# Two heads' attention scores at a time over 32 rows each, in three banks, with reordered router and feature steps

## The edit

Each score product now contracts over the 32 rows of its own head, straight out of the query and key tiles; the masked copies and the GpSimd work that made them are gone. TensorE makes the scores of two heads in one of four slots (3, 6, 9, 12), alternating between the two heads' rows; heads go round banks 5, 6 and 7. VectorE's maximum and ScalarE's exponential of the two heads follow in the next slot and the one after. `attn_out` swaps its two banks. `exp_route(·, 0)` moves from the end of ScalarE's image into the next image, behind `take_g` 2 and 3. Of the eight feature sums of image t+2, the last two move from the end of VectorE's image into slots 6 and 7 of the next one. The one-time split of the expert weights uses part of the exponentials' tile in place of the masked queries.

```diff
@@ -235,7 +234,7 @@
             raw_slots = [EX[:, i, :, :] for i in range(RAW_SLOTS)]
-            split_slots = [QM[:, 4 * i:4 * i + 4, :].rearrange("p (s c) n -> p s c n", s=2).bitcast(F32R) for i in range(2)]
+            split_slots = [EX[:, RAW_SLOTS + 2 * i:RAW_SLOTS + 2 * i + 2, :, :].bitcast(F32R) for i in range(2)]
             spare = A[:, :, :, :].rearrange("p a b c -> p (a b c)")[:, 0:TT * ROW].rearrange("p (k w) -> p k w", k=TT)
...
@@ -271,12 +270,16 @@
 
-            SCORE_SLOTS = (3, 4, 5, 6, 7, 9, 10, 12)
+            PAIR_SLOTS = (3, 6, 9, 12)
 
 
             SPLITS = (6, 10, 13)
             FEATS = QUARTERS * CH
             G_DVE = (5, 7)
+
+            def head_bank(h):
+                return 5 + h % 3
+
             G_BANKS = (0, 1, 6)
...
@@ -348,8 +351,8 @@
                 load_feats(0, 2, range(2, FEATS))
+                move_splits(range(SPLITS[2], 3 * E6))
                 load_feats(0, 3, range(0, 2))
-                move_splits(range(SPLITS[2], 3 * E6))
                 sp.wait_ge(spare_stored, 16)
...
@@ -606,28 +609,32 @@
 
-                def attn_scores(a, h):
-                    if h == 0:
+                def attn_scores(a, pair):
+
+                    m = 2 * pair // HPC
+                    if pair == 0:
+                        wait(pe, aq_taken, at(a, CH, CH))
                         wait(pe, ak_taken, at(a, CH, CH))
-                    elif h == 1:
+                    else:
+                        wait(pe, as_exped, at(a, HEADS * LH, (2 * pair - 1) * LH))
                         wait(pe, av_taken, at(a, 1, 1))
-                    else:
-                        wait(pe, as_exped, at(a, HEADS * LH, (h - 1) * LH))
-                    wait(pe, qm_ready, at(a, HEADS, h + 1))
                     for i in range(LH):
-                        last = mm(halved(6 + h % 2)[:, i, :], QM[:, h, i * P:(i + 1) * P], K[:, h // HPC, :],
-                                  start=True, stop=True)
-                    last.then_inc(as_made, 1)
+                        for j in range(2):
+                            rows = slice((2 * pair + j) % HPC * D, ((2 * pair + j) % HPC + 1) * D)
+                            ins = mm(halved(head_bank(2 * pair + j))[:, i, :], AQ[rows, m, i * P:(i + 1) * P], K[rows, m, :],
+                                     start=True, stop=True)
+                            if i == LH - 1:
+                                ins.then_inc(as_made, 1)
 
                 def attn_out(a, m):
                     wait(pe, vs_ready, at(a, CH, m + 1))
                     if m == 0:
-                        wait(pe, as_exped, at(a, HEADS * LH, (HEADS - 1) * LH))
+                        wait(pe, as_exped, at(a, HEADS * LH, (HEADS - 2) * LH))
                     else:
                         wait(pe, as_exped, at(a, HEADS * LH, HEADS * LH))
                     for i in range(LH):
                         for j in range(HPC):
-                            last = mm(banks[6 + m][j * D:(j + 1) * D, 0:LOC], VS[:, i, m * HPC + j, :], EX[:, m * HPC + j, i, :],
+                            last = mm(banks[7 - m][j * D:(j + 1) * D, 0:LOC], VS[:, i, m * HPC + j, :], EX[:, m * HPC + j, i, :],
                                       start=(i == 0), stop=(i == LH - 1))
...
@@ -681,7 +688,7 @@
                             if p == 1: attn_v(a)
-                            if p in SCORE_SLOTS: attn_scores(a, SCORE_SLOTS.index(p))
+                            if p in PAIR_SLOTS: attn_scores(a, PAIR_SLOTS.index(p))
                         if ROUTE and p == 1: prefix(r)
...
@@ -841,7 +848,7 @@
                     for i in range(LH):
-                        act.activation(EX[:, h, i, :], halved(6 + h % 2)[:, i, :], ACT.Exp, bias=nmax[:, h, i:i + 1],
+                        act.activation(EX[:, h, i, :], halved(head_bank(h))[:, i, :], ACT.Exp, bias=nmax[:, h, i:i + 1],
                                        accum_out=esum[:, h, i:i + 1]).then_inc(as_exped, 1)
...
@@ -870,6 +877,7 @@
                     if T: take_gs(t, range(2, 4))
+                    if ROUTE: exp_route(r, 0)
                     if T: take_gs(t, range(4, 6))
...
@@ -879,7 +887,8 @@
                             if p == 1: take_attn_k(a)
-                            if p - 1 in SCORE_SLOTS: exp_attn(a, SCORE_SLOTS.index(p - 1))
+                            for j in range(2):
+                                if p - 1 - j in PAIR_SLOTS: exp_attn(a, 2 * PAIR_SLOTS.index(p - 1 - j) + j)
                         if ROUTE and p == 0: exp_route(r, 1)
...
@@ -899,7 +908,6 @@
                         take_router(a)
-                        exp_route(a, 0)
 
...
@@ -1115,7 +1123,7 @@
 
-                    dve.scalar_tensor_tensor(O[:, m, :], GT[:, m, :], 1.0, banks[6 + m][:, 0:LOC],
+                    dve.scalar_tensor_tensor(O[:, m, :], GT[:, m, :], 1.0, banks[7 - m][:, 0:LOC],
                                              ALU.add, ALU.mult).then_inc(ao_taken, 1)
...
@@ -1207,14 +1215,16 @@
                         if T and p == 13: softmax_divide(t, 0)
-                        if B and p - 1 in SCORE_SLOTS: max_attn(a, SCORE_SLOTS.index(p - 1))
+                        for j in range(2):
+                            if B and p - 1 - j in PAIR_SLOTS: max_attn(a, 2 * PAIR_SLOTS.index(p - 1 - j) + j)
                         if T:
                             if p in (5, 9, 13): take_scores(t, (p - 5) // 4)
                         if B and p == 15: scale_v(a, 1)
                         if T:
                             pixel_stats(t, p)
                             if p == 14: take_probs(t, 0)
-                            if not B and p < FEATS: sum_feats(t + 1, range(p, p + 1))
+                            if not B and p < 6: sum_feats(t + 1, range(p, p + 1))
+                            if more and p in (6, 7): sum_feats(t + 1, range(p, p + 1))
                         if B:
...
@@ -1235,17 +1245,17 @@
                         take_probs(t, 1)
-                        if after: sum_feats(t + 2, range(2, 4))
+                        if after: sum_feats(t + 2, range(2, 3))
                         if more: q_low(t + 1)
                     if B:
                         add_attn(a)
                         stats_attn(a)
                     if T:
-                        if after: sum_feats(t + 2, range(4, 5))
+                        if after: sum_feats(t + 2, range(3, 4))
                         if more: take_qs(t + 1, 1)
                     if B: norm_u(a)
                     if T:
-                        if after: sum_feats(t + 2, range(5, FEATS))
+                        if after: sum_feats(t + 2, range(4, 6))
                         if more: take_qs(t + 1, 3)
...
@@ -1342,14 +1352,6 @@
 
-                def mask_q(a):
-
-                    wait(pool, aq_taken, at(a, CH, CH))
-                    wait(pool, as_made, at(a, HEADS, 0))
-                    for h in range(HEADS):
-                        pool.tensor_tensor(QM[:, h, :], AQ[:, h // HPC, :], headmask[:, h % HPC:h % HPC + 1].to_broadcast([P, LOC]),
-                                           ALU.mult).then_inc(qm_ready, 1)
-
                 def h0_parts(t):
...
@@ -1381,7 +1383,6 @@
                     T, B, ROUTE = t is not None, a is not None, r is not None
-                    if B: mask_q(a)
                     if T:
```

More of the change, by code:

```diff
@@ L147, in build @@
         n_ready, n_turned, n_taken = sem("n_ready"), sem("n_turned"), sem("n_taken")
-        aq_made, aq_taken, qm_ready = sem("aq_made"), sem("aq_taken"), sem("q_masked_ready")
+        aq_made, aq_taken = sem("aq_made"), sem("aq_taken")
         ak_made, ak_taken = sem("ak_made"), sem("ak_taken")
@@ L188, in build @@
             pixmask = sb(one, "pixel_token_mask", SH)
-            headmask = sb(one, "head_mask", HPC)
             vcol = sb(one, "vectors_cols", len(VECS), CH)
@@ L208, in build @@
             NT, HT = sb(one, "normed_turned", CH, LOC), sb(one, "h0_turned", CH, LOC)
-            QM, K = sb(one, "q_masked", HEADS, LOC), sb(one, "k", CH, LOC)
+            K = sb(one, "k", CH, LOC)
             V, VS = sb(one, "v", LH, HEADS, D), sb(one, "v_scaled", LH, HEADS, D)
@@ L382, in _ @@
                 sp.wait_ge(split_stored[1], 16 * 9)
-            SETUP_LOADS = 16 * (16 + 4 + len(VECS) + 1 + 2 * CH)
+            SETUP_LOADS = 16 * (15 + 4 + len(VECS) + 1 + 2 * CH)
             @block.tensor
@@ L734, in _ @@
                     (row_w, vecs[KVW, :].partition_broadcast(P)), (row_b, vecs[KVB, :].partition_broadcast(P)),
-                    (pixmask[:, :], masks_in[:, 0:SH]), (headmask[:, :], masks_in[:, SH:SH + HPC]),
+                    (pixmask[:, :], masks_in[:, 0:SH]),
                     (pb_raw, vecs[PB, :].partition_broadcast(P)), (bf_row[:, :], vecs[BFINAL, :].partition_broadcast(P)),
@@ L1100, in max_attn @@
                     wait(dve, as_made, at(a, HEADS, h + 1))
-                    dve.tensor_reduce(nmax[:, h, :], halved(6 + h % 2), AX.X, ALU.max, negate=True).then_inc(as_max, 1)
```

(1 more changed line is left out.)

## The computation

```python
x = features.reshape(b, c, h, s, w, s)                    # b=32, c=256, h=w=16, s=4
reduce_feats = x.mean((3, 5)).reshape(b, c, hw).transpose(0, 2, 1)
...                                                       # pooling by 8-head attention over each token's 16 pixels
q, k, v = jnp.split(normed @ W_qkv.T, 3, axis=-1)         # to_heads: 8 heads, D = 32
gate = jax.nn.sigmoid(to_heads(x @ W_gate.T + b_gate))
scores = jnp.einsum('bhid,bhjd->bhij', q, k) * D ** (-0.5)
attn = jax.nn.softmax(scores, axis=-1)
out = jnp.einsum('bhij,bhid->bhjd', attn, v) * gate
...
expert_logits = jax.nn.softmax(rh @ router_w2 + router_b2, axis=-1)
top_w, top_i = jax.lax.top_k(expert_logits, 2)
...                                                       # three-layer experts, weighted sum, two layer norms
```

## Where the time went without the edit

| | before |
|---|---|
| time, median of 3 | 3060.36 us (3057.97 to 3061.3) |
| profiled execution: time / span | 3060.05 us / 3058.0 us |
| busy: PE / PEld / DVE / ACT / POOL | 2670.3 / 2375.2 / 2186.7 / 1447.9 / 1302.5 us |
| one image in the steady part, start to start of the same transpose (L564) | 75.0 us |
| score products, L618: busy, instructions | 276.6 us, 1024 |
| query masking on POOL, L1350: busy, instructions | 147.5 us, 256 |

### One profiled run, no edit

The page is one execution under the profiler, slowest core; times in us unless marked ns, Lnnn a source line. Parts: engine busy times, 40 slices in busy tenths (PEclk is TensorE's granted clock), DMA queues, the critical chain, the costliest instruction groups (busy, mean ns, idle before and its releaser), DMA issues. The chain is left out here.

```text
span 3058.0 us, 60954 instructions
## 1 busy us (share of the span) xinstructions
PE 2670.3 (87%) x19420; PEld 2375.2 (78%) x19420; DVE 2186.7 (72%) x5313; ACT 1447.9 (47%) x3197; POOL 1302.5 (43%) x1954
## 2 busy tenths in 40 slices
PE   3689999999999999999999999999999994999970
PEld 2678888888888888888888888888888883877860
DVE  4567777777777777777777777777777554777765
ACT  0345444444444444444445545454445432665654
POOL 2344444444444444444444444444444332566565
PEclk9689999999999999999999999999999887999995
DMA  6554444444444444444444444444443302777858
GB/s 206 192 189 139 142 143 142 141 141 142 141 141 138 141 142 142 140 141 142 141 145 144 144 144 138 138 138 138 138 138 124 127 8 86 262 274 268 268 199 335
DMA packets 158413, 484.78 MB, mean 159 GB/s; under 512 B 24224, under 2 KB 63648, under 8 KB 154016
## 3 DMA queue, kind: packets, MB, share of 16 engines
q1 hardware_dynamic: 129744, 438.11, 43.5%
q0 software_dynamic: 13248, 36.72, 3.1%
q10 hardware_dynamic: 15344, 9.00, 1.0%
HBM read 428.69 MB, written 110.76 MB: 176 GB/s over the span
## 5 line engine op out<-in xcount | busy, mean ns | idle before, releaser
L731 ACT ACTIVATE score_weights_or_pooled<-bank 128x512 f32<-128x512 f32 x448 | 348.2, 826 | 419.2 <-PE bank L539 406.5
L509 PE MATMUL bank<-score_weights_or_pooled,x_image 128*128 128x64 f32 x4096 | 518.0, 271 | 3.1 <-DVE h_turned L1042 3.1
L1037 DVE BATCH_NORM_STATS2 bn_pixels<-x_turned 128x6 f32<-128x256 f32 x1024 | 380.4, 416 | 179.6 <-ACT x_turned L731 169.0
L509 PEld LDWEIGHTS bank<-score_weights_or_pooled,x_image 128*128 128x128 f32 x4096 | 503.5, 194 | 3.3 <-DVE h_turned L1042 3.3
L539 PEld LDWEIGHTS bank<-attn_spread,x_turned 128*128 128x128 f32 x4096 | 488.8, 198 | 16.0 <-issue 9.8
L539 PE MATMUL bank<-attn_spread,x_turned 128*128 128x64 f32 x4096 | 493.3, 280 | 0.3 <-POOL attn_spread L1341 0.3
L731 ACT ACTIVATE x_turned<-bank 128x512 f32<-128x512 f32 x512 | 306.3, 598 | 366.6 <-PE bank L498 362.4
L934 DVE TENSOR_REDUCE feats<-feats_pixels 128x64 f32<-128x1024 f32 x248 | 301.6, 1216 | 223.9 <-DMA feats_pixels<-in_x 223.9
L498 PE MATMUL bank<-ident,x_image 128*128 128x128 f32 x2048 | 315.1, 277 | 1.3 <-DVE score_weights_or_pooled L1031 1.3
L498 PEld LDWEIGHTS bank<-ident,x_image 128*128 128x128 f32 x2048 | 254.0, 147 | 36.9 <-issue 8.4
L1341 POOL TENSOR_TENSOR attn_spread<-attn_scaled,pixel_token_mask 128x512 f32<-128x512 f32 x128 | 165.4, 1311 | 274.1 <-DVE attn_scaled L1075 274.1
(11 more groups left out here) (265 smaller groups left out, 5471.8 us busy)
## 6 DMA issues: line engine op xcount, KB each, us to landing
x_image<-in_x SPq DMA_DIRECT2D x128, 1024.0 KB, 5.3
feats_pixels<-in_x SPq DMA_DIRECT2D x248, 512.0 KB, 4.3
layer_weights<-expert_weights_split SPq DMA_DIRECT2D x111, 512.0 KB, 6.1
rows_by_expert<-spare_rows SPq DMA_DIRECT2D x206, 264.0 KB, 4.4
rows<-rows_by_expert SPq DMA_DIRECT2D x37, 528.0 KB, 6.9
sums<-expert_sums SPq DMA_DIRECT2D x8, 2048.0 KB, 23.4
expert_weights_split<-q_masked SPq DMA_DIRECT2D x18, 512.0 KB, 3.0
out_dram<-sums ACTq DMA_DIRECT2D x8, 1024.0 KB, 5.6
```

Of the source, the lines that this page charges most:

```text
L509: last = mm(banks[2 + q % 2][:, (g % GPQ) * SH:(g % GPQ + 1) * SH], pixels(c, g), G[:, c, g * LPG:(g + 1) * LPG, :], start=(c == 0), stop= ...
L731: return act.activation(out, in_, ACT.Copy)
L1037: dve.bn_stats(st[:, 2 * p + j, :], XT[:, 2 * p + j, :]).then_inc(stats_done, 1)
```

## On the chip

Run time went up by 6.3%.

The changed kernel takes 3253.26 us (3246.04 to 3257.53, 4 runs) against 3060.83 us before (3057.97 to 3063.18, 4 runs): a ratio of 1.0627, 95% interval 1.0605 to 1.0648. It is 6.3% slower.

A forecast was written before the change was run, and what follows sets the result against it. TensorE's own work was taken to bound the 16 slots, and waits on ScalarE and VectorE the meeting of images. 3 + 2 - 0.7 = 4.3 us for each of 31 images, 133 us, gave 2927; predicted 2925 us, between 2850 and 2995.

The forecast's parts named there:

- Two heads' scores side by side save 3 us an image: In the 16 slots: a pair on separate rows takes 0.92 us, not 1.84; 3.7 us less per image, counted as 3.
- The meeting of two images gains 2 us, as ScalarE no longer stands at the router's exponential and two sums are out of VectorE's way: Where two images meet: TensorE's 2.84 us wait for score weights should go; less VectorE's new exponential wait, 2 us gained.
- VectorE, with two sums more in the slots, will run nearly full and finish late; 0.7 us off: In the slots: two sums bring VectorE to 27.9 us busy in about 28.5; its lateness takes 0.7 us off the gain.
- The strongest way to slower, row products that do not overlap and a costly wait for the exponential, at 3090 us: Scores and meeting: no overlap, and VectorE's exponential wait costs some 1 us an image more; 3090 us, slower given 0.05.

## Afterwards

### Why the prediction was wrong

The prediction was 2925 us, between 2850 and 2995; the kernel took 3253 us. **The main cause is TensorE's clock: a wait for VectorE of 3.6 us in each image lets the granted clock fall to 0.50, and the pooling behind it then runs at half speed (32 of its instructions take 7.09 us, where they take 3.79 at 1.00).** With the same wait filled with useless products the clock stayed at 1.00 and the kernel took 2990.8 us, 262 us less, in spite of the added work. An image then took 73.2 us against 75.1 before the change, a gain of 1.9 us where 4.3 were forecast; the wait's own length, 3.1 us more than before where 0.7 were counted, makes up the rest.

- *Two heads' scores side by side save 3 us an image*: right. A pair occupies 1.06 us in place of 2 x 0.92, four times 0.78 = 3.1 us. Only 1.31 us arrived as shorter slots; with the feature sums put back, 2.48 us did.
- *The meeting of two images gains 2 us, as ScalarE no longer stands at the router's exponential and two sums are out of VectorE's way*: undersized, and the mechanism is only part of it. It gave 3.17 us; the 2.84 us wait of TensorE fell to 0.37 us, and the clock in the meeting rose from 0.69 to 1.00. But with the exponential and the sums both back in their old places and the pair scores kept, the meeting already gained 2.0 us. There VectorE began its last feature sum 0.5 us ahead of TensorE's projection, where it had begun it 2.1 us behind; that the longer pooling gave it the time is likely, and was not tried. VectorE's new wait for the moved exponential, 2.43 us, is there as forecast.
- *VectorE, with two sums more in the slots, will run nearly full and finish late; 0.7 us off*: this step failed, in two ways. The lateness was undersized: the sum, 27.9 us busy in a stretch of 28.5 (32.03 less the 3 counted would be 29.0), took VectorE's idle time as usable, but it lies in the first three slots, before any maximum can be taken. From there VectorE was busy for 24.9 of the 26.3 us to the last scaling, so TensorE's gain in the slots turned into a wait at their end, 0.49 to 3.60 us. And the lateness was priced as time alone. The wait grew by 3.1 us; the second half of `attn_out` and the pooling behind it, at the clock of 0.50, grew by 8.6 us in the image shown and by 8.1 on average. The kernel before had shown this price already, at the end of its image loop, where the wait for the last scaled values is 2.76 us and the same 32 pooling instructions take 7.09 in place of 3.79 us (timeline of TensorE, then the window of the pooling, with the granted clock third from the end):
```profile
2403.09 1.94 PE L630 MATMUL bank<-attn_exp,v_scaled 128*32 128x256 f32 x16 [2.76 <-DVE v_scaled L1109]
2404.96 7.09 PE L539 MATMUL bank<-attn_spread,x_turned 128*128 128x64 f32 x32
```
```profile
2404.00:2420.00 16.00, 16.00 (x83) 15.19 (x76) 5.85 (x21) 2.93 (x6) 3.25 (x7) 0.50 0.66 230
```
- *The strongest way to slower, row products that do not overlap and a costly wait for the exponential, at 3090 us*: neither happened. Row products did overlap, and the meeting got shorter with VectorE's new wait in it. The slower outcome came through the term that had been taken as the smallest.

Which part of the change opens the wait was tried apart. The pair scores alone do it: with the sums and the exponential put back, the wait was 2.94 us, the clock in pooling 0.50, and the kernel took 3255.5 us. With the sums alone put back it took 3197.2 us. So beside the pair scores the moved exponential gives 58 us and the moved sums cost 56. The two sums alone, on the kernel before, made a wait of 1.35 us without a fall of the clock in pooling, and the kernel took 3021.7 us, 1.45% less than before. Part of the wait is the scaling beside GpSimd, which at that time spreads the pooling's probabilities over the pixels: with the spreading let go after it, the scaling took 0.49 us in place of 2.37, the wait fell to 1.74 us, and the kernel took 3131.1 us. It was still slower than before, as the clock still fell to 0.50 in pooling, behind that wait and shorter ones that followed it (0.5 us, in some images a third of 0.8).

In the image loop the granted clock is 1.00 ahead of the wait, 0.83 over it and 0.50 after it. The last scaling reads two tiles, `v` and `exp_sum`; in the changed kernel it overlaps GpSimd's spreading (2.53 us from 1613.94) and takes 2.37 us, ahead of the spreading it took 0.49 us. What makes it slower beside the spreading no run shows.

Not settled: how much of the wait an order of VectorE's work with the last scaling clear of the spreading and further ahead would remove; it was not tried.

### What to carry to other kernels

When a change shortens the engine that sets the pace, look at what the next engine's free time is made of: idle time ahead of the first input is no room, and an engine that is full from there on turns the gain into a wait at the end of the stretch. Where the granted clock falls behind a new wait of TensorE, as here from 1.00 to 0.50, price the wait by the work that follows it at the lower clock, not by its own length alone; here 3.1 us of wait cost 8.1 us more. To tell the two apart, fill the wait with useless products: what comes back, here 262 us, is the clock's share. A stretch of the kernel at hand that already has such a wait shows the price beforehand, as the end of this one's image loop did.

### What the hardware showed that was not expected

- A lowered clock outlasted full business. In the changed kernel TensorE was busy without a gap for 14.8 us of pooling and stayed at 0.50; it was back at 1.00 after the query product that followed, which itself took 3.17 us where it takes 1.89 us at 1.00 (in the kernel before). Before the change, after a wait of 2.84 us at the meeting of two images, the clock was at 0.50 to 0.52 for 4.5 us and then at 1.00.
- How long a single wait was did not decide by itself whether the clock fell. Before the second half of `attn_out` a wait of 1.78 us in the kernel before, at the end of its image loop, was followed by 0.50; one of 2.06 us in the kernel with the two sums alone moved, in its first image, by 1.00.
- Two products over 32 rows each, on different rows and into different banks, cost 1.06 us for the eight instructions of two heads, 15% more than the four over 128 rows of one head (0.92 us).
- Moving two sums off the end of VectorE's image, with the order of loads that goes with it and nothing else, made the kernel before 1.45% faster; TensorE's first wait at the meeting fell from 2.84 to 1.19 us in it.
